# First attention of a two-layer kernel: the next head pair's bias tables and weights, loaded in one piece or in column parts over five groups

**Profiler page.** The page is one execution under the profiler, slowest core; times in us unless marked ns, Lnnn a source line. Parts: engine busy times, 40 slices in busy tenths (PEclk is TensorE's granted clock), DMA queues, the critical chain, the costliest instruction groups (busy, mean ns, idle before and its releaser), DMA issues. The chain is left out here.

```text
span 1421.6 us, 21164 instructions
## 1 busy us (share of the span) xinstructions
PE 1225.0 (86%) x7037; PEld 734.2 (52%) x7037; DVE 1002.9 (71%) x2439; ACT 650.5 (46%) x1270; POOL 592.0 (42%) x344
## 2 busy tenths in 40 slices
PE   5899899999999999999985999995598887966566
PEld 2344555454554555545543666662366665844444
DVE  4778688787887878878873444447489888264796
ACT  2666466565665656656641222223277773002221
POOL 1776567675776767767660000001123332010143
PEclk9999999999999999999996899996699997576597
DMA  5355756657566575665552100001000001010000
GB/s 177 91 145 144 196 144 184 156 148 199 149 182 158 148 196 146 185 159 146 147 149 54 31 12 23 22 1 31 1 1 2 3 1 23 23 45 1 0 8 22
DMA packets 139144, 129.88 MB, mean 91 GB/s; under 512 B 22556, under 2 KB 136160, under 8 KB 138992
## 3 DMA queue, kind: packets, MB, share of 16 engines
q1 hardware_dynamic: 139042, 128.60, 35.0%
HBM read 26.64 MB, written 1.23 MB: 20 GB/s over the span
## 5 line engine op out<-in xcount | busy, mean ns | idle before, releaser
L528 POOL TENSOR_TENSOR probs<-probs,row_inv 128x1024 f32<-128x1024 f32 x256 | 479.6, 1895 | 225.2 <-DVE row_inv L477 225.2
L537 ACT ACTIVATE probs<-probs,neg_max 128x1024 f32<-128x1024 f32 x256 | 293.6, 1148 | 282.0 <-DVE neg_max L472 282.0
L472 DVE CUSTOM_DVE_ANT_0 probs<-scores,bias_table 128x1024 f32<-128x1024 f32 x256 | 301.2, 1212 | 31.0 <-PE scores L351 30.5
L425 PE MATMUL out_ps<-probsT,v 128*64 128x256 f32 x2048 | 262.5, 401 | 28.9 <-issue 23.1
L351 PE MATMUL scores<-kT,qT 64*128 64x512 f32 x1024 | 256.0, 618 | 14.4 <-DVE neg_max L472 14.2
L485 DVE STREAM_TRANSPOSE flat<-probs 128x1024 f32<-128x1024 f32 x192 | 234.0, 1230 | 38.8 <-DMA probsT<-flat 37.0
L425 PEld LDWEIGHTS out_ps<-probsT,v 128*64 128x64 f32 x2048 | 144.1, 142 | 182.1 <-issue 102.2
L351 PEld LDWEIGHTS scores<-kT,qT 64*128 64x128 f32 x1024 | 88.7, 187 | 132.1 <-issue 71.8
L660 PE MATMUL hidden_ps<-XT,w 128*128 128x512 f32 x256 | 118.5, 606 | 0.4 <-DVE hidden L743 0.4
L871 POOL TENSOR_TENSOR l_probs_n<-l_probs,l_inv 128x1024 f32<-128x1024 f32 x32 | 60.6, 1895 | 138.7 <-DVE l_inv L1000 138.7
L477 DVE RECIPROCAL row_inv<-row_sums 128x1 f32<-128x1 f32 x256 | 39.2, 153 | 84.8 <-ACT probs L537 84.8
(11 more groups left out here) (272 smaller groups left out, 1647.3 us busy)
## 6 DMA issues: line engine op xcount, KB each, us to landing
probsT<-flat SPq DMA_DIRECT2D x1024, 96.0 KB, 2.2
bias_table<-bias_vec SPq DMA_DIRECT2D x16, 960.0 KB, 7.4
w<-in_L_ffn_w SPq DMA_DIRECT2D x16, 128.0 KB, 2.1
X<-in_L_attn_x SPq DMA_DIRECT2D x2, 512.0 KB, 5.2
w_qkv<-in_L_attn_Wkv SPq DMA_DIRECT2D x16, 64.0 KB, 2.1
w2s<-in_L_ffn_w SPq DMA_DIRECT2D x8, 128.0 KB, 2.2
slot_rows<-rank_dram SPq DMA_DIRECT2D x2, 512.0 KB
out<-X SPq DMA_DIRECT2D x4, 256.0 KB, 2.3
```

The lines of the kernel that those rows point to most:

```text
L425: last = pe.matmul(out_ps[h * DH:(h + 1) * DH, cols], v[:, b, kb, h * DH:(h + 1) * DH], probsT[:, slot, 2 * h:2 * h + 2, :, kb * BLOCK:(kb ...
L472: dve.tensor_tensor_reduce(probs[:, m % RING, h, :], scores[:, h, :], table[:, parity, h, t * P:t * P + SEQ], -1.0, 3e38, ALU.add, ALU.min ...
L528: pool.tensor_tensor(probs[:, m % RING, h, :], probs[:, m % RING, h, :], inv[:, m % RING, h:h + 1].broadcast_to([P, SEQ]), ALU.mult).then_ ...
L537: act.activation(probs[:, m % RING, h, :], probs[:, m % RING, h, :], ACT.Exp, bias=neg_max[:, m % RING, h:h + 1], scale=-1.0, accum_out=su ...
```

**Old kernel.**

| | before |
|---|---|
| median of 3 runs (lowest, highest) | 1424.28 us (1417.23, 1432.01) |
| profiled execution, its own time | 1423.51 us |
| its span | 1421.6 us |
| busy in the span: TensorE, VectorE, ScalarE, GpSimd | 1225.0, 1002.9, 650.5, 592.0 us |
| VectorE: bias and maximum, L472 (256 times) | 301.2 us |
| VectorE: block transposes, L485 (192 times) | 234.0 us |
| GpSimd: scaling, L528 (256 times) | 479.6 us |
| ScalarE: exponentials, L537 (256 times) | 293.6 us |
| DMA traffic of the main queue | 128.60 MB, busy 35.0% of 16 engines' span |

**Task.**

```python
def _L0_attn_ref(x, Wq, Wkv, Wo, bo, rel_emb):     # on the layer-normed x, 2 x 1024 x 128
    q, k, v = heads(x @ Wq), *map(heads, split(x @ Wkv, 2))      # 16 heads of 64
    sim = q @ k.T * 64 ** -0.5
    sim = sim + rel_emb[bucket(key_pos - query_pos)]             # 32 buckets, a value per head
    attn = softmax(sim)
    return merge_heads(attn @ v) @ Wo + bo
```

**Patch.** Behind the moves of a pair's groups 0 to 4 there now stands one fifth of the next pair's load each: columns `384 * part` to `384 * part + 384` of both tables, and one of the three weight blocks behind groups 0, 1 and 2. The first two pairs are loaded as before. VectorE's count of table arrivals follows the larger number of DMAs. The bytes of the tables and weights are the same; the load of a pair is 13 DMAs and not 5.

```diff
-def toeplitz_rows(vec, head):
-    row = vec[ds(head, 1), 0:TABLE_W]
-    return bass.AP(row.tensor, row.offset, [[1, P], [1, TABLE_W]])
+def toeplitz_rows(vec, head, first=0, width=TABLE_W):
+    row = vec[ds(head, 1), first:first + width]
+    return bass.AP(row.tensor, row.offset, [[1, P], [1, width]])
...
+    TABLE_PARTS = 5
+    TABLE_PART = TABLE_W // TABLE_PARTS
...
+            def load_part(pair, part):
+                parity = pair % 2
+                sources = (Wq[:, pair * P:(pair + 1) * P], Wkv[:, pair * P:(pair + 1) * P],
+                           Wkv[:, L0_HEADS * DH + pair * P:L0_HEADS * DH + (pair + 1) * P])
+                if part < 3:
+                    sp.dma_start(W[:, parity, part, :], sources[part]).then_inc(weights_in[parity], 16)
+                lo, width = part * TABLE_PART, TABLE_PART
+                for h in range(2):
+                    sp.dma_start(table[:, parity, h, lo:lo + width],
+                                 toeplitz_rows(S.bias_vec, 2 * pair + h, lo, width)).then_inc(tables_in[parity], 16)
...
             for G in range(GROUPS):
                 move(G)
                 pair, part = divmod(G, BATCH * TILE_STEPS // PER_GROUP)
-                if part == 0 and 0 < pair < L0_PAIRS - 1:
-                    sp.wait_ge(biased, 2 * TILE_STEPS * BATCH * pair)
-                    load(pair + 1)
+                if part < TABLE_PARTS and 0 < pair < L0_PAIRS - 1:
+                    if part == 0:
+                        sp.wait_ge(biased, 2 * TILE_STEPS * BATCH * pair)
+                    load_part(pair + 1, part)
...
-                    dve.wait_ge(tables_in[parity], 32 * (u // 4 + 1))
+                    dve.wait_ge(tables_in[parity], 32 + 32 * TABLE_PARTS * (u // 4))
```

**Estimate beforehand.** The prediction took VectorE to set the first attention's pace, with waits behind loads on its path. A gain of 2.1 to 3.6 us per load, 13 to 22 over six, gave 1408 us, range 1397 to 1424 (8 chances in 10).

**Effect.** New time over old: 1.0154, so slower.

| | before | after |
|---|---|---|
| median of 4 runs (lowest, highest) | 1425.82 us (1417.23, 1432.01) | 1446.89 us (1444.71, 1450.17) |
| span of the profiled execution | 1421.6 us | 1444.0 us |
| busy: VectorE, GpSimd | 1002.9, 592.0 us | 1002.5, 591.6 us |
| DMA traffic of the main queue | 128.60 MB | 128.61 MB |

The change makes the kernel slower: the ratio is 1.0154, with a 95% interval of 1.0096 to 1.0212, about 21 us. VectorE and GpSimd do the same work in the same busy time, so the 22.4 us by which the span grew are waiting.

A forecast was written before the change was run, and what follows sets the result against it.

The forecast's parts named there:

- VectorE sets the pace, a group takes it 10.5 us: First attention: VectorE sets the pace, about 10.5 us per group with hardly a gap; the queue's 16 issues take 9.6 us.
- The sign that was read and not followed: SyncE's queue in the first attention: the prediction noted that it shows almost no waiting and has little spare.
- Smaller pieces ahead of a move leave less wait, and 13 to 22 us are gained: Moves behind loads: parts leave 1 to 2.5 us of wait per load, gaining 2.1 to 3.6 us, 13 to 22 over six.
- A move behind the load loses about 2.4 us to its data: Move behind a load: 14.2 us against 11.8 without company; 2.7 us lost to the load's issues, about 2.4 to its data.
- Eight added issues, about 4 us of queue time per pair: SyncE's queue: eight more issues per pair, about 4 us; a three-issue part overruns a group by about 0.7 us.
- Weights and tables land ahead of use: Next pair's loads in the first attention: spread over groups, weights and tables still arrive before they are needed.
- The other side: SyncE's queue already full: eight issues lengthen every pair by about 4 us plus slower small rows; about 1432 us, slower 0.06.

**Why the prediction was wrong.**

The prediction was 1408 us, in a range from 1397 to 1424; 1446.89 us was measured. The main cause: SyncE's DMA queue, and not VectorE, sets the pace of this attention. It issues 1024 DMAs of 96 KB, 16 for each of 64 groups, which carry the blocks that VectorE has transposed from one of two buffers to their places; such 16 are called a move. The queue does this without a rest, so a DMA added to it lengthens the stage by about its issue. The change adds eight to the load of each next pair, 4.63 us in the traced one, some 27 us over six loads. The time between moves, summed over the trace, rises from 22.9 to 50.0 us, and the span by 22.4 us; the rest of the difference is that the moves themselves took 2.7 us less in sum and the first began 2.1 us sooner. With the 13 DMAs of each load all behind the pair's first move, weights and tables as early as before, the kernel took 1451.09 us. With the same 13 DMAs issued by ScalarE it took 1403.24 us, and the time between moves fell to 6.8 us. That is 20.9 us below the kernel before, of which the time between moves explains 16.1; the traced execution also was 4.7 us shorter behind the last move, for which no run shows a reason.

- **"VectorE sets the pace, a group takes it 10.5 us."** This is the step that failed. The prediction multiplied 16 issues by their median of 0.60 us, got 9.6 us of a group's 10.5, and concluded that the queue had a little to spare. The issues start 0.64 us apart, not 0.60, so an undisturbed move takes 10.2 us; some single issues take 1.1 us and more, and the mean move takes 10.7 us, in the kernel before as after, with 0.10 us to the next. Nothing is spare. VectorE's 10.5 us per group was the queue's rhythm handed on through the two buffers, with VectorE waiting or not according to how far behind the queue happened to be: without its waits for moves and scores a group takes VectorE 10.2 us on average, worked out from the starts of its bias passes.
- **The sign that was read and not followed.** The prediction noted that the queue hardly waits for VectorE (1.9 us in the whole attention). A queue that hardly waits for those who feed it has work lying ready nearly all the time: it is full. The trace allows that reading because 93% of the moves' issue records before are 0.58 to 0.61 us long, which leaves no room in them for a wait, and the next one mostly begins 0.04 us behind. The Trainium skill, "Perfetto Trace Analysis", section "DMA Instruction — HWDGE (DVE, Sync)", says that the reported span begins when all semaphores are satisfied and ends when the sequencer is free for the next instruction; these records agree.
- **"Smaller pieces ahead of a move leave less wait, and 13 to 22 us are gained."** The waits of nearly 5 us behind each whole load were real, but they were not an amount that bunching had added: they were the place where the load's issue time, and the lag of the groups around it, came due. Spreading the load with its five DMAs kept the time (ratio 0.9996, interval 0.9976 to 1.0017), with 51 waits for moves of at most 3.1 us, where the kernel before had 23, six of them of 3.75 to 5.28 us. In the change itself the wait for moves fell by 5.1 us only.
- **"A move behind the load loses about 2.4 us to its data."** In the load that this was read from it was issue time as well: the move's 16 issues ran for 12.04 us and not 9.6. The tables' data did delay landings, up to 7.9 us for the move's first DMA, but its last landed 2.7 us after its issue (some 3.5 on average over the six loads, 2.2 without a load).
- **"Eight added issues, about 4 us of queue time per pair."** Rightly sized (4.63 us), but wrongly entered: the sum counted 1 to 2.5 us of remaining wait per load, as if the rest vanished into slack. On this queue it entered nearly whole: the attention, from the first move's start to the last one's end, grew by 24.4 us.
- **"Weights and tables land ahead of use."** Missed for the third weight block: it was issued behind the move of the pair's third group, and TensorE waited 23.5 us for it over six loads; the tables were in time. It looked like the whole explanation, since VectorE's wait for the scores rose by 27.7 us. It was not: with all weight blocks sent with the first part the kernel took 1446.91 us, and with a separate wait for the third block 1447.57 us. In both the wait moved to the moves (67.2 and 71.3 us). The late block was where a late queue was noticed first.
- **The other side.** The prediction's strongest way to be slower was a queue already full, lengthened by about 4 us per pair, and that happened. Its time, 1432 us, was too low, because it still set a gain against the added issues; 1425.8 plus six times 4.63 would be 1453.6 us, and 1446.89 was measured.

One point stays open. Every kernel has 39 to 55 issues of a move that start more than 0.7 us after the one before, 27 to 33 us in all beyond the usual 0.64 each. Most of this goes with packets of a DMA queue that the page lists as "instruction" (q8): while the moves run the trace has 32 of them in each kernel, some 16 KB each, about one for 32 issues, and 31 or all of the 32 fall at such a late issue, with 24 to 29 us of the sum. That SyncE's queue stands still while its own code is loaded would fit; no run changes it, so it is not shown.

With the load on ScalarE the queue is still without rest (0.1 us between moves), so it still sets the pace there, but VectorE is close behind: its waits for moves and scores are down to 26.1 and 7.0 us. By an estimate from these two, a further relief of the queue alone would win some 33 us at most.

**What to carry to other kernels.**

Before a transfer is cut into pieces, add up what its queue already does: number of issues times the distance from start to start, against the time of the stage. A queue whose records follow each other without a gap and which hardly waits for anybody can be the bottleneck, as here, where the DMA engines were busy for 64% of the attention (60 to 755 us of the kernel before) and a compute engine seemed to set the rhythm. Taking DMAs off that queue to another engine's helped here, and a better placing of the same DMAs did not. And a wait that is new after a change need not be its cost: take it away alone, and see whether the time or only the name of the wait changes.

**What the runs showed of the hardware.**

- The time that a DMA holds the issuing queue hardly depended on its bytes: for the table loads the median is 0.43 us with 960 KB before and 0.45 us with 192 KB after, for the 96 KB moves 0.60 us. The place in the queue counted for more: a whole table issued directly behind a move took 0.59 us. What sets an issue's length beyond that is not shown.
- The loads' data slow the landing of the moves beside them from either queue: the median from issue to landing is 2.2 us in every kernel, the longest 7.9 us before and 5.6 us with the loads on ScalarE's queue. What the second queue saved is issue time. The Trainium skill, "DMA: Bandwidth & Descriptors", section "Issuing engines are not separate DMA queues", says that DMAs started by different engines run on the same 16 DMA engines and that several issuers save only the time it takes the sequencer to start a DMA, "which is usually small relative to the DMA itself". The late landings agree with the first part. As to the second, that time is 0.60 us here beside 2.2 us to landing, and 1024 of them, 0.64 us apart, make some 655 us of a stage of 707; the measurement decides: taking the 13 starts of each load off SyncE's queue made the kernel 43.7 us faster than with them on it.
- A wait cost TensorE twice here. Its granted clock around one wait for the late weight block in the kernel after (stretch, us, busy time, granted clock, DMA share, GB/s):

```profile
260.70:264.20 3.50, 0.01 (x1) 0.81 0.57 147
264.20:266.20 2.00, 2.00 (x4) 0.50 0.97 111
266.20:269.80 3.60, 3.60 (x9) 0.52 0.98 232
269.80:275.00 5.20, 5.20 (x32) 1.00 0.53 133
```

  After 3.5 us with almost nothing to do TensorE worked at the lower of its two levels, 1.2 GHz, for some 5.6 us, before it was back at 2.4. The first two products of the weights took 2.08 us at that level, where the median of one is 0.60. The wait of VectorE that followed the weight wait of 3.5 us was 5.24 us. It cost nothing in the end, as the two kernels without that wait were no faster (1446.91 and 1447.57 us).
